# Top-k attention: negated maxima by a one-element reduce, and a wait placed later in the step

### Which function is being tuned?

```python
scores = jnp.einsum('bhqd,bhkd->bhqk', q, k) / math.sqrt(D_HEAD)
scores = jnp.where(causal, neg_inf, scores)
vals, idx = jax.lax.top_k(scores, K_S)                  # K_S = 32
masked = jnp.full_like(scores, -jnp.inf)
masked = jnp.put_along_axis(masked, idx, vals, axis=-1, inplace=False)
attn = jax.nn.softmax(masked, axis=-1)
out = jnp.einsum('bhqk,bhkd->bhqd', attn, v)
```

### What does the change do?

The two negated maxima of a step come from a maximum over one element with negation instead of a multiplication by -1. The wait for the two final maxima of the step before stood ahead of a step's first maxima; it stands now ahead of the step's first replacement, the first instruction that writes `work0`. The values are the same, and so are the semaphores and the order of VectorE's instructions.

```diff
                     if n == 0:
                         cht.need(done[1])
-                        v.tensor_scalar(nmx0[:, y, :], vals0[:, y, :, 0], -1.0, None, ALU.mult).then_inc(s["mx"], 1)
+                        v.tensor_reduce(nmx0[:, y, :], vals0[:, y, :, 0:1], AX, ALU.max, negate=True)\
+                         .then_inc(s["mx"], 1)
 
                 def replace(p, n):
                     y = p % 2
                     src = ssb0[:, y, :] if n == 0 else work0[:, :]
+                    if n == 0 and b * 64 + p:
+                        v.wait_ge(s["th"], (b * 64 + p) * 2)
                     for i, (lo, hi) in enumerate(TK.parts(p)):
...
                             if gp >= 2:
                                 v.wait_ge(s["k"], gp * 2 - 2)
                                 v.wait_ge(s["e"], gp * 2 - 2)
-                            if gp:
-                                v.wait_ge(s["th"], gp * 2)
```

### What does the profiler show before the change?

One profiled execution on the slowest core, in us unless ns is written; L12 is line 12 of the kernel. 1 busy time (PEld: TensorE's weight loads), 2 busy tenths in 40 slices (PEclk: granted clock), 3 DMA queues, 4 the chain that ended last, 5 costly groups with the idle time before them and its releaser, 6 DMA issues. The chain is left out here.

```text
span 5888.3 us, 83300 instructions
## 1 busy us (share of the span) xinstructions
PE 4488.0 (76%) x30341; PEld 2880.0 (49%) x30341; DVE 4093.8 (70%) x8423; ACT 2749.0 (47%) x6039; POOL 1902.6 (32%) x1563
## 2 busy tenths in 40 slices
PE   4444468988777678988777678998877686999776
PEld 2333345666434454666533454666533453666334
DVE  6999957888787646888788646888788656223630
ACT  2344424766244533666445351666445350554333
POOL 2555512444323421444333430444333431000001
PEclk7665579999888789999879788999988797999888
DMA  3000000000301120000111121000031101000312
GB/s 125 11 11 21 6 22 25 18 13 15 58 12 64 48 97 22 13 13 24 41 29 35 69 68 58 13 13 13 15 57 37 69 31 48 17 10 10 63 64 71
DMA packets 113332, 213.58 MB, mean 36 GB/s; under 512 B 25728, under 2 KB 70632, under 8 KB 109552
## 3 DMA queue, kind: packets, MB, share of 16 engines
q1 hardware_dynamic: 104736, 190.94, 11.7%
q0 software_dynamic: 6144, 16.79, 0.9%
q10 hardware_dynamic: 2048, 0.53, 0.0%
HBM read 154.38 MB, written 49.73 MB: 35 GB/s over the span
## 5 line engine op out<-in xcount | busy, mean ns | idle before, releaser
L1525 DVE MAX8 vals<-work 128x8 f32<-128x128 f32 (+7 forms) x1536 | 1081.1, 744 | 0.2
L1914 POOL TENSOR_SCALAR keep<-ssb,vals 128x128 bf16<-128x128 f32 (+7 forms) x512 | 875.2, 1721 | 0.0
L474 PE MATMUL ring<-ident,pr 128*128 128x128 f32 x2304 | 486.4, 331 | 450.8 <-POOL pr L1919 382.4
L1539 DVE MATCH_REPLACE8 work<-vals,work 128x128 f32<-128x128 f32 (+7 forms) x1024 | 751.1, 740 | 0.0
L1901 POOL TENSOR_TENSOR pool_step<-ones 128x2 f32<-128x2 f32 x256 | 49.6, 194 | 2124.7 <-DVE vals L1525 2123.9
L579 PE MATMUL pA<-SC 128*128 128x512 f32 (+3 forms) x1536 | 607.9, 505 | 66.4 <-DVE SC L1687 33.5
L1919 POOL TENSOR_TENSOR pr<-keep,pr 128x128 f32<-128x128 bf16 (+7 forms) x512 | 647.3, 1285 | 0.0
L474 PEld LDWEIGHTS ring<-ident,pr 128*128 128x128 f32 x2304 | 330.2, 169 | 606.3 <-POOL pr L1919 406.6
L1525 DVE MAX8 vals<-ssb 128x8 f32<-128x128 f32 (+7 forms) x512 | 363.3, 751 | 319.3 <-ACT ssb L1135 301.6
L1147 ACT ACTIVATE prT<-ring 128x512 f32<-128x512 f32 (+1 forms) x768 | 381.9, 500 | 387.8 <-PE ring L474 386.2
L1673 DVE TENSOR_REDUCE nmax<-pA 128x1 f32<-128x512 f32 (+7 forms) x512 | 384.1, 750 | 251.5 <-PE pA L580 250.6
(11 more groups left out here) (232 smaller groups left out, 8213.7 us busy)
## 6 DMA issues: line engine op xcount, KB each, us to landing
SC<-in_w SPq DMA_DIRECT2D x64, 512.0 KB, 7.1
stage<-parts SPq DMA_DIRECT2D x384, 64.0 KB, 2.4
parts<-SC SPq DMA_DIRECT2D x72, 256.0 KB, 2.8
SC<-parts SPq DMA_DIRECT2D x144, 128.0 KB, 7.7
SC<-in_wqkv SPq DMA_DIRECT2D x32, 384.0 KB, 2.9
rows_out<-SC SPq DMA_DIRECT2D x92, 128.0 KB, 1.7
SC<-rows_in SPq DMA_DIRECT2D x20, 512.0 KB, 3.9
SC<-in_ffn_we SPq DMA_DIRECT2D x4, 2048.0 KB, 10.3
```

The source lines that it names most:

```text
L474: mm = pe.transpose(r[:, blk % 4 * P:blk % 4 * P + P], pr0[:, p % 2, blk * P:blk * P + P], ident[:, :])
L1525: m = v.max(vals0[:, y, i, 8 * n:8 * n + 8], src[:, lo:hi])
L1539: done[i] = cht.mark(v.match_replace(out=work0[:, lo:hi], in_to_replace=vals0[:, y, i, 8 * n:8 * n + 8], in_values=src[:, lo:hi], imm_valu ...
L1914: pool.tensor_scalar(keep0[:, lo:hi], ssb0[:, p % 2, lo:hi], vals0[:, p % 2, i, TOPK - 1:TOPK], None, ALU.is_ge).then_inc(s["k"], 1)
```

### How fast was the old version?

| | before |
|---|---|
| median of the timed runs | 5887.12 us (5883.22 to 5887.49) |
| span of the profiled execution | 5888.3 us |
| TensorE busy | 4488.0 us (76%) |
| VectorE busy | 4093.8 us (70%) |
| ScalarE busy | 2749.0 us (47%) |
| GpSimd busy | 1902.6 us (32%) |
| MAX8 of the top-k, VectorE | 1444.4 us, x2048 |
| MATCH_REPLACE8 of the top-k, VectorE | 1131.1 us, x1536 |
| negated maxima (`nmx0`), VectorE | 119.9 us, x256 |

### What was expected?

The prediction took VectorE to bound batch 0's 64 steps, and TensorE and VectorE to take turns in the other 192. About 25 us from batch 0 plus 30 us from the others made 55 us less, 5832 us, range 5795 to 5872.

### Faster or slower?

New time over old: 0.9934, so faster.

The median went from 5887.31 us to 5852.29 us (5837.97 to 5856.03, four runs), a ratio of 0.9934 with a 95% interval of 0.9921 to 0.9947. That is 31 to 47 us less; the forecast was 55 us less, 5832 us. The profiled execution of the change is the shortest of its four, 14 us under the median, so what its rows gain late in the kernel is more than the timed runs show.

A forecast was written before the change was run, and what follows sets the result against it.

The forecast's parts named there:

- The suspicion: Negation, all 256 steps: the 468 ns multiplication seems to wait beside GpSimd, the reduce should not; 0.3 us less a step.
- what was said of it: Moved wait, between steps: the gap of 0.13 us goes, and with the usual overlap of neighbours perhaps 0.2 us.
- the loop through GpSimd, TensorE and ScalarE: Batch 0: scores come only 0.44 us ahead of use, so this loop soon binds; about 25 of 32 us gained.
- the term of the interleaved steps: The other 192 steps, among stages where TensorE and VectorE take turns: a third of 192 x 0.5 = 96 us, 30 us.
- The strongest way to the other side: Denser VectorE stream meets GpSimd and score loop worse, reduce waits too, interleaved stages lose batch 0's gain: 5905 us; slower 0.03.

### Why was the prediction right in direction and too high in size?

The forecast of 55 us less was 25 us from the steps of batch 0 and 30 us from the other 192 steps, which are spread among later stages. The first term was too low and the second far too high. That the two misses have opposite signs is luck: with batch 0 at its 30 us the same sum would have been 60 us, against 35 measured.

- **The main cause of the 35 us is the 64 top-k steps of batch 0, which VectorE bounds.** There VectorE is busy for 97% of the time, so most of what it is spared is time of the kernel. The stretch from the first maxima of its first step to those of its last, 63 steps, went from 663.8 to 633.4 us, from 10.54 to 10.05 us a step. With both edits in batch 0 alone it took 633.3 us, and the kernel 5863.73 us against 5889.6; with both edits in all other steps and not in batch 0 it took 663.7 us, and the kernel 5883.85. TensorE's clock is not needed for it: granted 0.60 in that stretch before and 0.62 with the change, it was still 0.60 where the moved wait alone won 7.8 us and where a multiplication split in two won 13.9.
- **Two thirds of that come from the negation, which no longer waits for GpSimd.** The forecast was a reduce of some 160 ns instead of a multiplication of 468; it took 155 ns, each of 256 between 154 and 158. With the reduce alone the 63 steps took 20.0 us less and the kernel 5868.6 us, 21 us less. The suspicion that the multiplication waits on something with GpSimd held: without a GpSimd instruction beside it, it took 170 ns at most, with one 497 in the mean, and in an instance of 1.53 us it ended 0.02 us after GpSimd's product. Split into two multiplications of one element, it took 142 to 155 ns each time and the kernel, in one run, 5872.53 us against 5886.51. The Trainium skill has the mode with two ports need an even or equal outermost non-unit dimension, with operands in SBUF (VectorE: DVE Perf Modes, "Mode 2×_2P — use both read ports for one tensor"). Two elements can be halved and one can't, and the trace agrees with that reading, 142 to 155 ns for one and up to 1916 for two; that the ports are what is waited for is the skill's account, and the runs show only the wait.
- **The moved wait did in batch 0 what was said of it, a gap of 0.13 us turned into an overlap of 0.08.** The wait at the first replacement cost nothing that the trace shows. But the two edits aren't independent: with the moved wait alone the 63 steps took 7.8 us less, not the 13 us of 64 x 0.21. Part of the loss is that the multiplication came earlier to the same GpSimd instruction (33.65 us in 63 steps instead of 31.41), and part that VectorE waited longer for the scores (22.2 us instead of 18.7). The kernel took 5881.02 us, 8.6 us less.
- **In batch 0 the forecast was too low: 25 us of the 32 that VectorE is spared, because the loop through GpSimd, TensorE and ScalarE would soon bind.** 30.4 us came. The forecast read the slack from one step, whose scores came 0.44 us ahead of their use; the median of the 63 steps was 1.12 us. The loop did begin to bind: the same step has 0.04 us left with the change, 27 of the 63 have less than 0.2 us where 6 had, and the waits for the scores rose from 18.7 to 21.0 us. That took about 2 us, not 7.
- **The step that failed is the term of the interleaved steps: a third of 96 us, 30 us on the path.** With both edits in those 192 steps alone, the negation took 58.5 us less of VectorE, and the kernel only 5.8 us less (3.5 to 14 by the interval of the ratio). In one stretch of the dense attention VectorE had 6.6 us less to do with the reduce alone, and it waited 7.0 us longer for TensorE and ScalarE in the same 555.2 us. The third was a guess with no row behind it; the row that would have told was VectorE's own waits in these stages. VectorE waited there for TensorE's products and for the scores, and whoever waits has time to give. The 96 us were too many as well: only 39 of the 192 steps began right behind the step before with the gap that the moved wait closes, so about 65 us were spared there, as an estimate (58.5 and 32 x 0.21).
- **The strongest way to the other side did not come.** The reduce never waited, and the denser stream of VectorE took nothing back: with both edits in the interleaved steps alone the time was not above that of the kernel before.
- What stays open: the small part behind batch 0. In the profiled execution of the change it was 20 us of its 52, in that of the kernel with both edits in the interleaved steps alone 6, and with the reduce alone nothing; the runs of the change spread over 18 us. Some 6 of the 20 us go with the clock: one stretch took 74.3 us with TensorE's granted clock at 1.00 (its upper level, 2.4 GHz) instead of 80.4 at 0.92, and in the profiled execution with both edits in batch 0 alone, where nothing of that stretch was changed, it took 74.3 us at 1.00 as well. In the dense attention of the second batch both edits in the interleaved steps win 1.8 us, which the reduce alone does not. The rest was not traced. The rows of that stretch at the end of the last batch's steps, before, with the change, and with both edits in batch 0 alone:

```profile
4760.70:4841.10 80.40, 69.81 (x378) 47.82 (x377) 33.20 (x66) 48.06 (x102) 24.31 (x20) 0.92 0.10 32
```

```profile
4715.60:4789.90 74.30, 63.73 (x378) 44.36 (x377) 30.90 (x65) 47.81 (x101) 24.34 (x20) 1.00 0.11 35
```

```profile
4734.70:4809.00 74.30, 63.62 (x378) 44.33 (x377) 32.34 (x67) 47.79 (x101) 24.34 (x20) 1.00 0.11 35
```

### What carries over to other kernels?

When a tiny operation has a mean far above its minimum, look at which engine is busy beside it: here a two-element multiplication took 170 ns alone and up to 1916 beside GpSimd, and another operation with the same result, or one element at a time, never waited. Then value what is spared stage by stage: where the engine is busy for 97% of the stretch count nearly all of it, less what the slack of many steps, and not of one, takes back, and where it waits for others count next to nothing until a row shows that somebody waits for it. A wait for the engine's own work just ahead cost 0.21 us here (a gap of 0.13 us against an overlap of 0.08), and could go behind an instruction that doesn't need it.

### What did the runs show of the hardware that was not expected?

The wait for GpSimd depends on what GpSimd does, and on when the multiplication begins. Beside GpSimd's product of two tensors it ended with the product (0.02 us after). Beside its comparison of one tensor there are two cases. Begun early in the comparison, the multiplication ended long before it, in the timeline of GpSimd and of VectorE before:

```profile
2014.54 2.52 POOL L1914 TENSOR_SCALAR keep<-ssb,vals 128x896 bf16<-128x896 f32 x1
```

```profile
2014.99 0.58 DVE L1532 TENSOR_SCALAR nmx<-vals 128x2 f32<-128x2 f32 x1
```

It went on at 2015.57 us, 1.03 us after the comparison's start and 1.49 us before its end. Begun later in a comparison of the same width, it ended 0.02 us after it:

```profile
1849.69 2.52 POOL L1914 TENSOR_SCALAR keep<-ssb,vals 128x896 bf16<-128x896 f32 x1
```

```profile
1851.72 0.51 DVE L1532 TENSOR_SCALAR nmx<-vals 128x2 f32<-128x2 f32 x1
```

All of them follow this: of 137 multiplications above 200 ns that began during a comparison, 103 ended at one early point of it (0.81, 0.92, 1.03 and 1.13 us after its start for 640, 768, 896 and 1024 columns), and the 34 that began behind that point ended 0.02 us after the comparison. The Trainium skill says that whoever starts first holds the pair for the whole instruction (SBUF — State Buffer, "Who interferes with whom"); the product agrees, with 0.02 us, and the comparison does not, as it let the multiplication in at 1.03 of its 2.52 us. Why it does so at that one point stays open.
